# Other widths for two of five batch units, and the parameter table on another DMA queue

### Which function is being tuned?

```python
emb = emb_tables[table_ids, cat_features]            # 26 tables x 2048 x 64
x = jnp.concatenate([numerical_features, emb_flat], axis=1)
linear_out = jax.nn.relu(x @ w_wide + b_wide)
h = x
for w, b in ((w0, b0), (w1, b1), (w2, b2), (w3, b3)):  # 1677 -> 1024 -> 1024 -> 512 -> 256
    h = jax.nn.relu(h @ w + b)
dnn_out = h @ w4 + b4
return jax.nn.sigmoid(dnn_out + linear_out)
```

### What does the change do?

Units 1 and 2 take 320 and 448 samples in place of 384 and 384; the sum stays 2048. The parameter table is issued on ScalarE's DMA queue, ahead of its other work, instead of second on SyncE's.

```diff
-UNITS = [256, 384, 384, 512, 512]
+UNITS = [256, 320, 448, 512, 512]
...
         def _(sp):
             sp.dma_start(cat_in[:], cat).then_inc(cat_here, 16)
-            sp.dma_start(par[:], params).then_inc(params_here, 16)
             sp.dma_start(wn_in, w0n).then_inc(wn_here, 16)
...
+            act.dma_start(par[:], params).then_inc(params_here, 16)
             act.wait_ge(w3_here, 16)
```

### What does the profiler show before the change?

One profiled execution on the slowest core, in us unless ns is written; L12 is line 12 of the kernel. 1 busy time (PEld: TensorE's weight loads), 2 busy tenths in 40 slices (PEclk: granted clock), 3 DMA queues, 4 the chain that ended last, 5 costly groups with the idle time before them and its releaser, 6 DMA issues.

```text
span 649.7 us, 8446 instructions
## 1 busy us (share of the span) xinstructions
PE 598.2 (92%) x3200; PEld 541.6 (83%) x3200; DVE 248.6 (38%) x419; ACT 259.0 (40%) x370; POOL 407.8 (63%) x423
## 2 busy tenths in 40 slices
PE   0195999989599999999999999999999999999997
PEld 0195999989599999999999888888887888888884
DVE  6344678412251432525263143162243234050214
ACT  4022456343253543346364223262335232361324
POOL 6777777777777777777777777777777770000000
PEclk9998999999799999999999999999999999999999
DMA  7658889898678885988887476766665576555500
GB/s 249 250 146 298 253 304 327 286 341 269 183 244 281 276 270 152 309 281 273 291 284 220 145 233 219 227 219 221 221 219 156 161 225 200 188 193 193 195 29 1
DMA packets 53126, 146.74 MB, mean 226 GB/s; under 512 B 10923, under 2 KB 11701, under 8 KB 53086
## 3 DMA queue, kind: packets, MB, share of 16 engines
q1 hardware_dynamic: 39764, 132.54, 58.8%
q0 software_dynamic: 13312, 13.66, 10.8%
q10 hardware_dynamic: 10, 0.01, 0.0%
HBM read 133.05 MB, written 13.12 MB: 225 GB/s over the span
## 4 chain that ended last, share of the span: by engine, by line
PE 72%; POOL 19%; issue 6%; DMA 1%; DVE 1%; ACT 0%; SPq 0%; DVEq 0%
PE bank L514 22%; PE bank L515 22%; PE bank L516 22%; POOL rows L229 19%; PE bank L525 2%; PE bank L524 2%; PE bank L530 1%; DMA rows<-emb,idx 1%; PE bank L544 1%; PE bank L528 0%; DMA par<-params 0%; DVE x_l L406 0%; DVE turned L400 0%; ACT x_h L264 0%; PE bank L615 0%
## 5 line engine op out<-in xcount | busy, mean ns | idle before, releaser
L229 POOL DMA_INDIRECT rows<-emb,idx x416 | 406.1, 976 | 129.0 <-issue 126.5
L243 ACT CAST w_h<-w_in 128x1024 fp32r<-128x1024 f32 x125 | 128.9, 1048 | 220.3 <-PE bank L516 103.9
L514 PE MATMUL bank<-x_h,w_h 128*128 128x384 f32 (+2 forms) x520 | 183.2, 352 | 16.9 <-DVE x_l L406 16.9
L515 PE MATMUL bank<-x_l,w_h 128*128 128x384 f32 (+2 forms) x520 | 182.3, 351 | 0.0
L516 PE MATMUL bank<-x_h,w_l 128*128 128x384 f32 (+2 forms) x520 | 182.2, 350 | 0.0
L514 PEld LDWEIGHTS bank<-x_h,w_h 128*128 128x128 f32 x520 | 100.6, 193 | 26.2 <-DVE x_l L406 18.1
L514 PE MATMUL bank<-even_h,w_h 128*128 128x384 f32 (+2 forms) x310 | 107.4, 347 | 0.1
L515 PEld LDWEIGHTS bank<-x_l,w_h 128*128 128x128 f32 x520 | 100.7, 194 | 8.1
L516 PEld LDWEIGHTS bank<-x_h,w_l 128*128 128x128 f32 x520 | 100.5, 193 | 8.1
L516 PE MATMUL bank<-even_h,w_l 128*128 128x384 f32 (+2 forms) x310 | 107.2, 346 | 0.0
L515 PE MATMUL bank<-even_l,w_h 128*128 128x384 f32 (+2 forms) x310 | 107.2, 346 | 0.0
(11 more groups left out here) (68 smaller groups left out, 462.6 us busy)
## 6 DMA issues: line engine op xcount, KB each, us to landing
w_l<-lo_kept SPq DMA_DIRECT2D x100, 512.0 KB, 3.9
w_in<-w0e SPq DMA_DIRECT2D x65, 512.0 KB, 6.6
w_in<-w SPq DMA_DIRECT2D x60, 512.0 KB, 5.1
lo_kept<-w_l SPq DMA_DIRECT2D x25, 512.0 KB, 6.4
rows<-emb,idx POOLq DMA_INDIRECT x416
h_f<-w SPq DMA_DIRECT2D x1, 512.0 KB, 5.1
h_f<-w0n SPq DMA_DIRECT2D x1, 308.0 KB
cat_in<-cat SPq DMA_DIRECT2D x1, 208.0 KB, 2.5
```

What stands on the lines that cost most here:

```text
L229: pool.indirect_dma_start(rows[q][:, c, :], None, emb, bass.IndirectOffsetOnAxis(ap=idx[:, at:at + 1], axis=0)).then_inc(rows_here[q], 16)
L243: nc.scalar.copy(w_h[:, s, :], w_in[:, s, :]).then_inc(w_hi, 1)
L514: nc.tensor.matmul(dst, wh[:, cols], xh, start=False, stop=False)
L515: nc.tensor.matmul(dst, wh[:, cols], xl, start=False, stop=False)
```

### How long did it take before?

| | before |
|---|---|
| median of 3 runs | 647.89 us (647.37 to 650.16) |
| profiled execution | 651.5 us, span 649.7 us |
| TensorE matmuls busy | 598.2 us (92%), 3200 of them |
| GpSimd busy | 407.8 us (63%) |
| ScalarE, VectorE busy | 259.0 us, 248.6 us |
| chain that ended last | TensorE 72%, GpSimd 19%, issue 6%, DMA 1% |
| mean granted TensorE clock | 0.988 |

### Did it help?

Run time stayed within half a per cent, up by 0.33%.

| | before | after |
|---|---|---|
| median of 20 runs | 649.33 us (646.06 to 652.99) | 651.29 us (649.39 to 655.32) |
| ratio to before | 1 | 1.0033 (95% interval 1.0018 to 1.0049) |
| profiled execution, its span | 651.5 us, 649.7 us | 651.71 us, 649.9 us |
| TensorE's waits for split input after its first matmul | 16.9 us, longest 7.1 | 12.8 us, longest 4.4 |
| chain: TensorE, GpSimd, DMA | 72%, 19%, 1% | 78%, 7%, 8% |

The account below looks back on a forecast made before the run. GpSimd's gathers were taken to bound the kernel until unit 1's last embedding rows arrive, TensorE after that. Unit 3 beginning near 349.5 instead of 353.5 gave 647.9 - 4 = 643.9 us, between 640.5 and 648.5.

Parts of the forecast that it names:

- reaches its tile ten near 159: Unit 1 at 320 columns: TensorE gets to input tile ten near 159 us, after the 112th gather lands near 155.5.
- the wait of 7.1 us at tile ten: Unit 1 before: TensorE idles 3.46 + 3.65 us for the 124th gather, then about 1.9 us lost to clock; forecast to go.
- The wait of 8 us in unit 2: Unit 2, tile ten: TensorE arrives at 263 us, rows ready near 271, so about 8 us wait plus 1.9 us lowered clock.
- the danger that the prediction named: Unit 1's weights, due in some 92 us instead of 108, delay unit 2's gathers by 8 us: 652 us; slower given 0.09.
- the gain that was forecast: Unit 3 begins near 349.5 us instead of 353.5, and the 4 us survive through units 3 and 4.
- The price of a matmul: On TensorE, from the profile: 116 ns at 256 columns, 167 at 384, 226 at 512; so some 143 at 320, 198 at 448.
- hardly moves: Units 1 and 2: TensorE's total time stays about the same with 320 and 448 columns; no size given.
- was to bring 0.4 us: Start of the kernel: the parameters leave a queue position earlier, worth about 0.4 us at the first gather.

### Why was the prediction wrong?

It forecast 643.9 us (640.5 to 648.5), a gain of 4; measured were 651.29 against 649.33, a loss of 2.0 us (ratio 1.0033, 1.0018 to 1.0049). Of the 7.4 us between 643.9 and 651.29, 1.4 are the starting point: 647.9 was the median of three runs, 649.33 that of twenty.

**The main cause.** The narrower unit 1 gives back less than the wider unit 2 costs, because the part of unit 1 ahead of its input tile four (counted from zero) does not get earlier. With 28 of the 78 gathers of unit 1 left out (those samples reuse rows of unit 0), the kernel before became 3.8 us faster (0.9941): that is what GpSimd's pace cost it there, and about all of that wait that a narrower unit 1 could remove. With the same gathers left out of both kernels the changed one is 5.0 us slower. Most of that is read from TensorE's traces. Input tile four of unit 1 starts when SyncE's queue lets it, whatever the unit's width: SyncE spends some 27 us in four rounds of storing a low half, waiting for it and loading the next. From the first of these stores to tile four pass 38.7, 38.5 and 39.1 us in three traces with 384 samples (before, the parameter table alone, fewer gathers) and 39.5, 40.0 and 38.0 in three with 320 (the full change, the units alone, fewer gathers). So the time that 320 columns save ahead of tile four (104 matmuls, 2.8 us) is spent waiting (0.7 + 4.4 us in the trace after, 1.9 before). Behind tile four, 530 matmuls up to unit 2 take 146.9 in place of 173.5 ns, 14.1 us less, and unit 2 takes 18.3 us more: a net cost of 4.2 us. The rest of the 5.0 has no cause shown. 5.0 less 3.8 is 1.2 us of loss; the other 1.0 of the measured 2 is what the same gathers are still worth in the changed kernel, a size not told from nothing.

**The step that failed** was that TensorE, "with narrower matmuls before it, reaches its tile ten near 159". In the trace after, it reaches it near 167 (219.96, the start of the wide sum, less 360 matmuls of 146.9 ns), no earlier than the 166.5 at which it was ready for it before. Three things make up nearly all of those 8 us: the wait in front of tile four rose by 3.1 us, the lowered clock behind that wait costs about 2.2 us (80.04 us from tile four to unit 2, where 530 matmuls at 146.9 ns take 77.9), and unit 1 began 2.0 us later. The prediction dealt only with the wait of 7.1 us at tile ten. That the wait of 1.9 us at tile four could grow stands in no term of its sum; it was the front of a limit that the faster unit ran into. With SyncE's four rounds taken apart in the changed kernel (all stores issued first, then the waits and loads), the wait before tile four fell to 0.36 us, the clock stayed at 1.00 and unit 3 began 3.1 us earlier, which shows that limit to be SyncE's queue; the time was 649.26 us, 2.2 less by the quotient.

**The wait of 7.1 us was taken for the typical one.** It is that of one execution, in which unit 0 ended early (unit 1 began at 120.48 us; in the five other traces with SyncE's rounds as they were, between 122.50 and 126.50). GpSimd's pace fixes tile ten under the units of before at 172.5 to 174.9 us in three traces, in which unit 1 begins between 120.48 and 124.44, so the later unit 0 ends, the less TensorE waits there; the runs of the kernel before with 28 gathers left out put the average worth at 3.8 us. Under the change the point that is fixed is tile four, and it follows SyncE: in three traces the first of the four rounds began at 103.28, 104.39 and 108.19 us, tile four at 143.29, 143.92 and 146.16, and unit 3 at 353.34, 353.34 and 356.43. No later wait for gathers takes up a late tile four. That is a reading of the traces; it was not timed by itself.

**The wait of 8 us in unit 2 did not come.** The rows landed as forecast (the transpose started at 266.87 us; 267.9 forecast), so the danger that the prediction named, weights that delay the gathers of unit 2 by 8 us, did not come either. But TensorE was at tile ten only at 275.1, where the rows would have let it begin near 271. Those 4 us are the gain that was forecast: unit 3 began at 353.34 us, not at 349.5.

**The price of a matmul was right in its drift, off in its level.** Forecast were 143 and 198 ns at 320 and 448 columns, 167 at 384; measured over long stretches 146.9, 202.2 and 173.5. Counting in stretches of 10 us takes in matmuls that overlap the edges, which made those at 384 look 4% cheaper. By these prices the new widths cost 1.3 us of TensorE time over the two units, so "hardly moves" held in fact. By the forecast's own prices it does not: 143 + 198 less twice 167 is 7 ns, 4.5 us over 640 matmuls, which the words "hardly moves" pass over. What mattered was which matmuls lie behind the tile that is pinned.

**The parameter table** was to bring 0.4 us. With that move alone the kernel took 649.95 us, 0.9998 (0.9976 to 1.0020). In the pair of traces, after and before, the table landed later, at 3.65 us against 3.43, and the first gather was issued at 4.90 against 4.68. No gain is seen; a small gain or loss is not excluded.

What stays open is how the loss divides between the two parts. With the units changed alone the ratio was 1.0008 (0.9981 to 1.0035), which holds both nothing and the whole. Nor do the times show that SyncE's rounds cost the changed units more than the old ones: taking them apart brought 2.2 us there and 0.6 us in the kernel before, by the quotients, and the intervals are too wide to tell the two apart.

### What carries over to other kernels?

When a wait is to be shortened, look for the next limit in the same stretch, even one that shows as a wait of 2 us only: making the stretch faster makes that wait grow by what was saved. Moving work from one stage to the next pays only for the part that lies behind the last point whose time something else fixes; ask what does not get earlier. And a wait that ends at a time set by another engine takes up the scatter of all that comes before it, so its length in one trace is a poor estimate of its worth; take the work of the other engine away and time that.

### What was not expected of the hardware?

The order of two DMA queues moved the start. With the parameter table on ScalarE's queue TensorE's first matmul came at 30.66, 31.13, 31.28 and 31.25 us in four traces; with it second on SyncE's, at 30.07, 30.24, 30.07 and 30.17. The table was issued earlier (0.74 us, not 1.18) and yet used later (first by VectorE at 3.75 us, not 3.53, in the pair of traces). At the start of unit 1 the delay can't be seen: 122.50 to 126.50 us in these four, 120.48 to 125.77 in the other four. The traces don't say why; the timed runs don't separate it from nothing.

A matmul of 512 columns follows the last after 226.3 ns (144.86 us from the start of unit 3 to that of unit 4 before, 640 matmuls at full clock). Going from 320 to 384 columns adds 26.6 ns, from 384 to 448 28.7. The Trainium skill, page "TensorE: Matmul & The Clock Gate", section "Back-to-back issue gap", gives about N/2.4 + 2.5 ns for an isolated matmul at full clock, 216 at 512 columns, and about 131 ns for a sustained stream of weight loads and matmuls at 512. This trace, a sustained stream, is some 10 ns above the first and far from the second; for this kernel the measured 226.3 ns holds.

In unit 1 TensorE's waits of 7.1 us (before), 6.0 (the parameter table alone), 4.4 (after) and 3.2 (the units alone) each lie in a stretch of 10 us with a mean granted clock of 0.66, part of it at 1.2 GHz. A wait of 2.6 us (the kernel before with the rounds taken apart) and one of 1.9 (before) lie in stretches with a clock of 1.00. The length of the wait does not part the two kinds: behind a wait of 2.48 us (the kernel before with 28 gathers left out) the clock did fall, to a mean of 0.93 and 0.90 in the stretches from 140 to 150 and from 150 to 160 us. A wait with a stretch at 0.66 costs its length and about 2 us more, here worked out at 1.9 us for the kernel before and 2.2 for the one after.
